# Expert stages with one DRAM row per token and choice, and the biases and low parts on VectorE

## What was changed

Each slot's result goes, unscaled, by a plain indirect DMA to a row of its own in `choice_rows` (row = choice x 1024 + token; pads have rows behind them), so no scatter waits for another except for its SBUF buffer. At the end of the stage the four choices of every token are read back in 8 loads of 512 KB, and VectorE adds each to x with the token's score as the scalar. The slots' scores and their matmuls go; the down bias (`scores_pe`, `x_init`) moves behind the last tile. The bias and the low part of the down weights move from GpSimd to VectorE. The one-hot tables are built by 64 small operations instead of six large ones. The last output is stored from x in four parts. Some fill-in matmuls (`keep_busy`) are added, also in the last steps of attention.

```diff
-        xn_rows, sums = (nc.dram_tensor(n, (T + 2 * P, D), F32, kind="Internal").ap() for n in ("xn_rows", "sums"))
+        xn_rows = nc.dram_tensor("xn_rows", (T, D), F32, kind="Internal").ap()
+        choice_rows = nc.dram_tensor("choice_rows", (TOPK * T + P * (2 * (TOPK * T + E * (2 * P - 1)) // (2 * P)), D), F32, kind="Internal").ap()
...
+            for n in range(NHALF):
+                for k in range(TOPK):
+                    sp.dma_start(m_part[k][:, 4 * n:4 * n + 4, :],
+                                 choice_rows[k * T + n * HALF:k * T + (n + 1) * HALF, :].rearrange("(b p) d -> p b d", p=P))\
+                      .then_inc(s[f"x_back{n}{k // 2}"], 16)
...
         def hots_dve(dve, s):
             for i in range(4):
-                dve.tensor_tensor(lo_hot[i // 2][:, 8 * (i % 2):8 * (i % 2) + 8, :], bcast(r_count, 1, 8),
-                                  bcast(m_lo_u[:, 8 * i:8 * i + 8], 2, P), ALU.is_equal).then_inc(s["lo_hots"], 1)
+                for q in range(8 * i, 8 * i + 8):
+                    dve.tensor_scalar(token_hot[:, q, :], r_count[:, 0:JH], m_hi[:, q:q + 1], r_token[:, q:q + 1], ALU.is_equal, ALU.mult)
+                    ins = dve.tensor_scalar(lo_hot[q // 16][:, q % 16, :], r_count, m_lo[:, q:q + 1], None, ALU.is_equal)
+                ins.then_inc(s["lo_hots"], 1)
...
+        def add_choices(dve, s, n):
+            if n == 0:
+                dve.wait_ge(*s.after("picked_scores", 1))
+                dve.wait_ge(*s.after("x_init", 4))
+            for k in range(TOPK):
+                if k % 2 == 0:
+                    dve.wait_ge(*s.after(f"x_back{n}{k // 2}", 32))
+                for b in range(4 * n, 4 * n + 4):
+                    q = TOPK * b + k
+                    ins = dve.scalar_tensor_tensor(x[:, b, :], m_part[k][:, b, :], m_score[:, q:q + 1], x[:, b, :], ALU.mult, ALU.add)
+                    if k == TOPK - 1 and b % 2:
+                        ins.then_inc(s["x_done"], 1)
+                if k < TOPK - 1:
+                    link(dve, "dve", ins)
...
             def y(j):
                 act.wait_ge(*s.after("down", j + 1))
-                act.wait_ge(*s.after("slot_scores", 1))
-                behind(act, s, "scattered", 32 * (j - 2))
-                for h in range(2):
-                    ins = act.activation(m_y[j % 3][:, h * D:(h + 1) * D], banks[4 + j % 2][:, h * D:(h + 1) * D], ACT.Copy,
-                                         scale=m_slot[:, 2 * j + h:2 * j + h + 1])
-                ins.then_inc(s["y_done"], 1)
+                if j >= 3:
+                    act.wait_ge(*s.after(f"scattered{j % 3}", 32 * (j // 3)))
+                act.activation(m_y[j % 3], banks[4 + j % 2][:], ACT.Copy).then_inc(s["y_done"], 1)
...
+            def bias(j):
+                raw_landed(dve, s, j)
+                dve.tensor_tensor(m_bias[j % 3], raw[j % 3][:, EW:EW + EB], bias_one[:], ALU.add).then_inc(s["bias"], 1)
+
+            def split_down_lo(j):
+                dve.wait_ge(*s.after("down_hi", j + 1))
+                dve.tensor_tensor(weights(j)[1][:, EW:], raw[j % 3][:, EW + EB:], weights(j)[0][:, EW:].bitcast(F32), ALU.subtract)\
+                   .then_inc(s["down_lo"], 1)
...
                 if j + 2 < NT:
+                    bias(j + 2)
                     split_lo(j + 2)
-                    x_lo(j + 2)
                 dve.wait_ge(*s.after("hid_hi", j + 1))
                 behind(dve, s, "down", j - 1)
                 dve.tensor_tensor(hid[j % 2][1][:], m_hid[j % 2], hid[j % 2][0][:].bitcast(F32), ALU.subtract).then_inc(s["hid_lo"], 1)
+                if j + 2 < NT:
+                    x_lo(j + 2)
+                if j + 1 < NT:
+                    split_down_lo(j + 1)
+            x_init(dve, s)
+            add_choices(dve, s, 0)
...
             def scatter(j):
                 pool.wait_ge(*s.after("y_done", j + 1))
-                if j == 0:
-                    pool.wait_ge(*s.after("acc_in", 32))
-                behind(pool, s, "scattered", 32 * j)
                 for h in range(2):
-                    of_half = bass.IndirectOffsetOnAxis(m_token[:, 2 * j + h:2 * j + h + 1], 0)
-                    pool.indirect_dma_start(sums, of_half, m_y[j % 3][:, h * D:(h + 1) * D], None, compute_op=ALU.add).then_inc(s["scattered"], 16)
+                    of_half = bass.IndirectOffsetOnAxis(m_to[:, 2 * j + h:2 * j + h + 1], 0)
+                    pool.indirect_dma_start(choice_rows, of_half, m_y[j % 3][:, h * D:(h + 1) * D], None).then_inc(s[f"scattered{j % 3}"], 16)
...
             for j in range(NT):
-                if j + 2 < NT:
-                    bias(j + 2)
                 if j + 3 < NT:
                     gather(j + 3)
                 if j:
                     scatter(j - 1)
-                if j + 1 < NT:
-                    split_down_lo(j + 1)
```

More of the change, by code:

```diff
@@ L569, in build @@
         at[0] = 0
-        route = cut(P + TOPK + QS + 32 + TB + JH)
+        route = cut(P + TOPK + QS + 32 + QS + JH)
         raw = [cut(EW + EB + ED) for _ in range(3)]
@@ L595, in build @@
         m_pos, m_score, m_pad = cut(QS), cut(QS), cut(JH)
-        m_slot_lo, m_slot = cut(JH), cut(JH)
-        m_pos_u, m_lo_u, m_hi_u, m_expert, m_token = (cut(n).bitcast(U32) for n in (QS, QS, QS, 32, JH))
-        m_score_hi, m_score_lo = (cut(QS).bitcast(F32R) for _ in range(2))
+        m_lo, m_hi = cut(QS), cut(QS)
+        m_pos_u, m_lo_u, m_hi_u, m_expert, m_to, m_from = (cut(n).bitcast(U32) for n in (QS, QS, QS, 32, JH, JH))
         assert at[0] <= 65 * 256 + 384
-        r_count, r_over, r_pick, r_tile, r_token, r_pad = parts_of(route, P, TOPK, QS, 32, TB, JH)
+        r_count, r_over, r_pick, r_tile, r_token, r_pad = parts_of(route, P, TOPK, QS, 32, QS, JH)
         lo_hot = [w1[i][:].rearrange("p c (q n) -> p (c q) n", n=P) for i in range(2)]
-        token_hot, hi_hot = (w[:].rearrange("p b d -> p (b d)")[:, 0:QS * JH].rearrange("p (q n) -> p q n", n=JH) for w in (w3[0], w2[1]))
-        hi_ones = hi_hot.bitcast(F32)
-        score_hot = [w[:].rearrange("p b d -> p (b d)")[:, 0:QS * JH].rearrange("p (q s n) -> p q s n", s=2, n=JH) for w in (w3[1], w2[0])]
+        token_hot = w3[0][:].rearrange("p b d -> p (b d)")[:, 0:QS * JH].rearrange("p (q n) -> p q n", n=JH)
+        m_part = [w[:].rearrange("p c f -> p (c f)").bitcast(F32).rearrange("p (b d) -> p b d", d=D) for w in (*w1, *w3)]
         xt_flat = [t[:].rearrange("p c t -> p (c t)") for t in (xt_hi, xt_lo)]
@@ L607, in build @@
                                    "w_hi w_lo down_hi down_lo bias".split(), NT)
[L608 to L611, removed]
+        MOE |= dict.fromkeys("logits centred exped masked scored scores_turned picked_scores indexed tokens experts".split(), 1)
+        MOE |= dict(logits_t=NHALF, logits_copied=NHALF, scores_copied=NHALF, ranked=2, lo_hots=4)
+        MOE |= dict(bias_out=4, x_init=4, route_in=16, xn_out=16, x_done=4, x_back00=32, x_back01=32, x_back10=32, x_back11=32)
+        MOE |= {f"scattered{i}": 32 * len(range(i, NT, 3)) for i in range(3)}
         MOE |= {f"raw_in{i}": 16 * len(range(i, NT, 3)) for i in range(3)}
@@ L637, in moe_sync @@
             sp.dma_start(xn_rows[0:T, :].rearrange("(b p) d -> p b d", p=P), xn[:]).then_inc(s["xn_out"], 16)
-            sp.dma_start(xn_rows[T:T + TILE, :].rearrange("(b p) d -> p b d", p=P), xn[:, 0:2, :]).then_inc(s["xn_out"], 16)
             sp.wait_ge(*s.after("experts", 1))
[L640 to L645, removed]
+            for j in range(NT):
                 load(j)
@@ L648, in moe_sync @@
                 attn_loads(sp, nxt[1], nxt[0])
[L649 to L653, removed]
+            for i in range(3):
+                sp.wait_ge(*s.after(f"scattered{i}", 32 * len(range(i, NT, 3))))
+            for n in range(NHALF):
[3 more added lines that the diff above has]
+                      .then_inc(s[f"x_back{n}{k // 2}"], 16)
         def router_pe(pe, s):
@@ L684, in tokens_pe @@
             ins.then_inc(s["indexed"], 1)
[L686 to L692, removed]
         def scores_pe(pe, s):
             pe.wait_ge(*s.after("scored", 1))
+            pe.wait_ge(*s.after("x_lo", NT))
             for b in range(TB):
-                ins = pe.transpose(banks[4 + b // 4][0:E, (b % 4) * P:(b % 4 + 1) * P], m_scores[:, b, :], ident[:])
+                ins = pe.transpose(banks[6 + b // 4][0:E, (b % 4) * P:(b % 4 + 1) * P], m_scores[:, b, :], ident[:])
             ins.then_inc(s["scores_turned"], 1)
             pe.wait_ge(*s.after("scores_copied", NHALF))
+            pe.wait_ge(*s.after("up_read", NT))
             for b in range(TB):
-                ins = pe.matmul(banks[INIT_BANK[b // 2]][:, (b % 2) * D:(b % 2 + 1) * D], m_scores_t[0:E, b * P:(b + 1) * P], down_b[:],
+                ins = pe.matmul(banks[b // 2][:, (b % 2) * D:(b % 2 + 1) * D], m_scores_t[0:E, b * P:(b + 1) * P], down_b[:],
                                 start=True, stop=True)
@@ L704, in scores_pe @@
```

(100 more changed lines are left out.)

## The computation

```python
x = x + 0.5 * moe(_layernorm(x))
# moe: T = 1024 tokens, H = 256, E = 16, TOP_K = 4
logits = x @ router_weight.T + router_bias
top_val, top_idx = lax.top_k(logits, TOP_K)
router_scores = zeros_like(logits).at[arange(T)[:, None], top_idx].set(softmax(top_val))
gate_up = einsum('th,ehd->etd', x, gate_up_proj) + gate_up_proj_bias[:, None, :]
gate = minimum(gate_up[..., ::2], 7.0); up = clip(gate_up[..., 1::2], -7.0, 7.0)
glu = gate * sigmoid(gate * 1.702)
out = einsum('etd,edh->eth', (up + 1.0) * glu, down_proj) + down_proj_bias[:, None, :]
out = (out * router_scores.T[:, :, None]).sum(axis=0)
```

## Baseline

| | before |
|---|---|
| median of 3 runs | 1295.78 us |
| the profiled execution: its time, its span | 1288.9 us, 1287.0 us |
| busy over the span: PE, VectorE, ScalarE, GpSimd | 972.0, 830.0, 529.8, 608.9 us |
| busy in 600 to 700 us, inside the first expert stage: PE, VectorE, ScalarE, GpSimd | 65.83, 74.58, 47.72, 87.20 us |
| in the same stretch: granted TensorE clock, DMA share, rate | 0.92, 0.65, 157 GB/s |
| one weight load of a tile | 770.0 KB, 4.3 us to landing |

### Its profile

One profiled execution on the slowest core, in us unless ns is written; L12 is line 12 of the kernel. 1 busy time (PEld: TensorE's weight loads), 2 busy tenths in 40 slices (PEclk: granted clock), 3 DMA queues, 4 the chain that ended last, 5 costly groups with the idle time before them and its releaser, 6 DMA issues. The chain is left out here.

```text
span 1287.0 us, 18152 instructions
## 1 busy us (share of the span) xinstructions
PE 972.0 (76%) x6733; PEld 731.0 (57%) x6733; DVE 830.0 (64%) x1317; ACT 529.8 (41%) x853; POOL 608.9 (47%) x573
## 2 busy tenths in 40 slices
PE   5999678888799696676765586888876966667762
PEld 4787443433587486666665573344334866666752
DVE  6456788663434777777767255766536787777772
ACT  3343235555333135444444232455540444444441
POOL 2003564300000068888888536011000688888884
PEclk9999769897999869989889885799977699898896
DMA  4100223200000155666667304032002556666663
GB/s 146 42 1 3 50 50 53 33 20 2 5 1 1 47 197 134 160 160 163 148 153 186 62 18 86 6 51 51 6 1 72 174 134 161 161 161 163 151 145 66
DMA packets 57477, 110.20 MB, mean 86 GB/s; under 512 B 14474, under 2 KB 40474, under 8 KB 57372
## 3 DMA queue, kind: packets, MB, share of 16 engines
q1 hardware_dynamic: 28236, 69.71, 17.8%
q0 software_dynamic: 27648, 38.82, 17.4%
q10 hardware_dynamic: 1504, 0.50, 0.2%
HBM read 74.46 MB, written 22.54 MB: 75 GB/s over the span
## 5 line engine op out<-in xcount | busy, mean ns | idle before, releaser
L1021 POOL DMA_INDIRECT sums<-arena x124 | 199.7, 1610 | 57.6 <-issue 33.5
L942 DVE TENSOR_TENSOR wr_lo<-arena,wr_hi 128x1024 fp32r<-128x1024 f32 x62 | 166.9, 2691 | 91.9 <-ACT wr_hi L889 91.8
L1560 DVE TENSOR_REDUCE row_max<-all_banks 128x2 f32<-128x1024 f32 (+2 forms) x192 | 177.2, 952 | 50.3 <-PE all_banks L1675 37.0
L1379 ACT ACTIVATE late_part<-all_banks 128x1024 f32<-128x1024 f32 (+1 forms) x192 | 152.3, 809 | 131.5 <-PE all_banks L1675 83.9
L329 POOL TENSOR_TENSOR rstd<-vareps,half_neg 128x4 f32<-128x4 f32 x12 | 12.5, 1039 | 345.7 <-DVE vareps L312 257.4
L1002 POOL DMA_INDIRECT arena<-xn_rows,arena x124 | 127.7, 1030 | 96.7 <-DVE arena L786 68.1
L389 PE MATMUL all_banks<-xt_hi,wr_hi 128*128 128x256 f32 x496 | 161.9, 327 | 1.2 <-issue 1.2
L389 PE MATMUL all_banks<-xt_lo,wr_hi 128*128 128x256 f32 x496 | 156.1, 315 | 0.0
L389 PE MATMUL all_banks<-xt_hi,wr_lo 128*128 128x256 f32 x496 | 155.4, 313 | 0.0
L824 PE MATMUL all_banks<-ident,arena 128*128 128x128 f32 x248 | 45.2, 312 | 106.6 <-DMA arena<-xn_rows,arena 106.5
L389 PEld LDWEIGHTS all_banks<-xt_hi,wr_hi 128*128 128x128 f32 x496 | 111.9, 226 | 2.0 <-issue 2.0
(11 more groups left out here) (260 smaller groups left out, 2293.4 us busy)
## 6 DMA issues: line engine op xcount, KB each, us to landing
arena<-in_moe_w SPq DMA_DIRECT2D x62, 770.0 KB, 4.3
stacked<-turned_hi POOLq DMA_DIRECT2D x32, 64.0 KB, 3.5
stacked<-turned_hi SPq DMA_DIRECT2D x32, 64.0 KB, 3.1
xn_rows<-xn SPq DMA_DIRECT2D x2, 1024.0 KB, 4.5
sums<-x SPq DMA_DIRECT2D x2, 1024.0 KB, 4.6
arena<-xn_rows,arena POOLq DMA_INDIRECT x124, 4.0
sums<-arena POOLq DMA_INDIRECT x124
late_part<-in_attn_wqkv SPq DMA_DIRECT2D x2, 768.0 KB
```

Source lines behind the costliest of these rows:

```text
L942: dve.tensor_tensor(weights(j)[1][:, 0:EW], raw[j % 3][:, 0:EW], weights(j)[0][:, 0:EW].bitcast(F32), ALU.subtract)\
L1021: pool.indirect_dma_start(sums, of_half, m_y[j % 3][:, h * D:(h + 1) * D], None, compute_op=ALU.add).then_inc(s["scattered"], 16)
L1379: act.activation(probs[unit % 2][:, 2 * pair:2 * pair + 2, 0:w], rings[ring_of["exp", job]][:, :, 0:w], ACT.Exp, scale=HD ** -0.5).then_in ...
L1560: dve.reduce_max(row_max[:, b, GH * g + 2 * pair:GH * g + 2 * pair + 2, c], rings[ring_of["max", job]][:, :, 0:w], axis=AX_X).then_inc(s[" ...
```

## Forecast, written ahead of the run

GpSimd was taken to bound the expert tiles before, VectorE after; 1296 - 124 (tiles) - 12 (ahead of them) + 23 (read-back) = 1183, with DMA crowding 1188 us, range 1150 to 1235.

## Measured

Run time went down by 10.2%.

The changed kernel took 1165.37 us (median of 4 runs, 1164.34 to 1183.74) against 1297.72 us before (median of 4): a ratio of 0.8978, 95% interval 0.8906 to 0.905. The slowest of the four, 1183.74 us, ran at a lower granted clock (0.879 against 0.894 to 0.902) and is not in the ratio. The profiled execution took 1164.5 us, its span is 1162.7 us, 124.3 us shorter than the span before.

What follows compares the result with a forecast made beforehand.

Steps and rivals of the forecast that it cites:

- GpSimd set the period before: Expert stages: two gathers, two adding scatters, down-weight low part and bias sum to 8.35 us of GpSimd's 8.52 us period.
- VectorE becomes the bound at 5.8 us plus waits: Tiles after the change: VectorE 6.35 - 2.56 + 1.21, plus 0.7 down part and 0.1 bias, is 5.8 us.
- the price of a gather: GpSimd's issues per tile: a gather stays at 1.0 us; four issues with gaps 5.2 us if plain scatters cost the same.
- The 6.5 us: Tile period after the change: VectorE's 5.8 us plus waits for ScalarE's high parts and a fuller DMA, an estimate.
- 124 us were forecast: Tiles of both expert stages: 62 tiles, each 2.0 us shorter.
- the 1024-wide low part would fall from 2.56 to 1.21 us: VectorE in the tiles: without GpSimd's two additions beside it, this operation takes 1.21 us, not 2.56.
- the way to a slower kernel that the prediction named: Tiles: indirect issues keep the low part at 2.56 us, down part 1.6, read-backs on top: 1318 us; slower chance 0.02.
- 12 us would be saved ahead of the tiles: Ahead of each stage's tiles: score tables, slot matmuls and copy into the sums go, some 6 us a stage.
- the read-back would cost 23 us net: Stage ends: reading 4.2 MB of choices at 179 GB/s, partly replacing serial last scatters, charged 10 to 12 us a stage.
- A further 5 us allowed for DMA crowding: Whole kernel: some DMA crowding raises the forecast from 1183 to 1188 us.

## Review

### Why the time fell inside the forecast's range although three of its steps were wrong

The forecast was 1188 us with a range of 1150 to 1235; measured were 1165.37 against 1297.72 us. The main cause of the gain is that GpSimd, which issued two gathers and two adding scatters per tile and did two small additions between them, had the work of a tile cut: the period of the 31 tiles fell from 8.11 to 5.93 us in the first expert stage and from 8.10 to 5.78 in the second, 134.9 us of the two profiled spans, whose difference is 124.3. TensorE's mean granted clock, 0.91 in the tiles before (530 to 700 us) and 0.99 after (560 to 640 us), does not explain this: in a kernel in which only the two additions had moved it was 0.87, and the tiles were shorter all the same.

**That GpSimd set the period before: right, but its sum came out by luck.** With the two additions put back on it, and the plain scatters kept, the kernel took 1253.2 us and a tile 7.46. With the additions moved but the adding scatters kept it took 1241.3 us, a tile 7.35. Alone the two parts give 57 and 45 us, together 132: when the additions go, the chain of adding scatters, each waiting for the last to land, comes next; when the scatters get shorter, the additions still fill GpSimd. The forecast showed this by adding the mean times of GpSimd's operations, 8.35 us, to nearly the whole of an 8.5 us period. But these times overlap: the 1.65 us of the low part begin while the scatter ahead of it is still being issued. In the chain of waits before (start us, us, engine and line) the two additions take 1.13 us each:

```profile
1216.07 1.57 POOL sums L1021
1217.64 1.13 POOL wr_lo L1011
1218.77 1.13 POOL arena L1007
```

The operations then fill 7.3 us of this period, and the gaps between them, which the sum left out, the other 1.2.

**That VectorE becomes the bound at 5.8 us plus waits: wrong.** This step failed at the price of a gather. It was put at 1.0 us, as before, which made GpSimd's four issues 5.2 us; in the changed kernel a gather took 1.34 us, the four issues with their gaps 5.89, and the tile 5.93. With one gather left out the tile took 5.48 us and the kernel 1143.4; with 0.5 us of work taken off VectorE the kernel took 1160.5, 0.4% less. VectorE's own period, about 5.5 us, was near the 5.8 forecast, but it stands second. The forecast got 5.8 from 74.58 us busy of 100, counted for a tile of 8.5 us; with the mean of 8.1 the same sum gives 5.5. The 6.5 us, an estimate with waits added, were too long by 0.6 to 0.7; with 8.5 us taken for before instead of 8.1, the two errors largely cancelled, and 124 us were forecast where the tiles gave 134.9. That the forecast came this near is luck: it named the wrong engine as the next bound, and its errors went opposite ways.

**That the 1024-wide low part would fall from 2.56 to 1.21 us: right.** It took 1.26 us. Before, it ran beside GpSimd's additions: in the tile at 604 us it took 3.06 us while the two additions were running, and 1.23 us in tiles where it met none. In the changed kernel, beside the indirect issues, it never took more than 1.30 us in 62 tiles, so the way to a slower kernel that the prediction named, with the issues slowing it as the additions did, did not happen. With the additions back on GpSimd it was at 2.28 us again. The meeting cost GpSimd too. Its 128x4 addition took 1.50 us on average in 560 to 720 us before, but at the start of a stage, where no low part was being made beside it, two of them took 0.37 us together (GpSimd's timeline before):

```profile
465.98 0.37 POOL L1007 TENSOR_TENSOR arena<-arena,bias_one 128x4 f32<-128x4 f32 x2
```

The Trainium skill has a rule for this on the page "SBUF — State Buffer", section "Who interferes with whom": a VectorE instruction with two inputs in SBUF contends with a GpSimd instruction that reads SBUF; that such a `tensor_tensor` takes only the read interface that the two engines share, while generating descriptors needs the write interface, it marks as inferred. By that rule both the 3.06 and the 1.30 us are as they should be, and the trace agrees.

**That 12 us would be saved ahead of the tiles: too much.** It was 4.7. The score tables and the slot matmuls went, but the one-hot tables are now 64 small operations of 0.27 to 0.30 us, 13.4 us from 441.7 us on, where six wide ones of 9.1 us together stood; the first gather of the stage left 2.9 us later after the router's start than before.

**That the read-back would cost 23 us net: too much.** It was 11.8. The price of 179 GB/s was read from a single weight load; while the eight reads ran in a row, the DMA engines moved 342 to 350 GB/s. What is left is mostly VectorE: 32 additions, 13.4 us a stage, of which in the first stage the second half's 6.8 us delay the attention behind it. And before, the end had its own queue of adding scatters, each pair 6.4 us after the last. With one choice read back instead of four the two ends were 19.3 us shorter. A further 5 us allowed for DMA crowding were not seen: the DMA moved 228 GB/s in the tiles, at 0.71 of its time, and a weight load landed in 4.7 us where it took 4.3 before.

Of the 23 us between forecast and time, the tiles account for about 11, the ends for 11 and the crowding for 5; the steps ahead take back 7 and the rest of attention 1 another 5. The remainder is that the medians lie 8 us further apart than the two profiled spans.

### What to carry to other kernels

When an engine that only issues and does small jobs sets a stage's period, add up its operations in one period, gaps included; if they fill it, moving any of them to an engine with room shortens the stage. Ask first what each of them runs beside: a 128x4 addition took 1.5 us on GpSimd while VectorE made the low part of the weights, about 0.2 us away from it, and 0.16 on VectorE. Take the operations from a chain of waits, where overlapping ones are not counted twice. After the change, make the same sum again with the new durations before naming the next bound: here two engines stood 0.45 us apart. Price a bulk read at the end of a stage by a rate with several transfers in flight, and then look at who has to add the data up.

### What was not expected of the hardware

A gather's issue, 1.0 us on average before the change, took 1.34 us in the tighter loop (560 to 640 us), 1.17 with 0.5 us of work taken off VectorE, 1.08 with the two additions back on GpSimd, and 1.02 when one of a tile's two gathers was left out; plain scatters took 0.98 to 1.12 us in these kernels. No run here says why. The adding scatters needed more of the DMA engines than plain ones for the same bytes; these are the software queue's rows in the pages of before and after (packets, MB, share of 16 engines):

```profile
q0 software_dynamic: 27648, 38.82, 17.4%
```

```profile
q0 software_dynamic: 15744, 38.82, 11.6%
```

In both kernels this queue also carries the same 124 gathers, so the difference, 27648 against 15744 packets for 38.82 MB, is put down to the scatters. The kernel with the adding scatters kept and the additions moved has 27648 packets too, the one with plain scatters and the additions put back 15744.
